# Second attention of a fused block kernel: query turned by a shuffle, scores of a unit in one run, one more causal mask added by VectorE

### What does this kernel compute?

```python
x = x + attn_a(layernorm(x))      # 16 heads, decaying scores, no mask
x = x + ffn(layernorm(x))
x = x + attn_b(layernorm(x))      # the layer of the change
x = x + ffn(layernorm(x))

def attn_b(x):
    q = (x @ wq.T) by heads; k = x @ wk; v = x @ wv      # k, v: one head
    q, k = rope(q), rope(k)      # [even*cos - odd*sin, odd*cos + even*sin]
    scores = q k^T / sqrt(8); scores = -inf where key > query
    return (softmax(scores) @ v) by tokens @ wo.T
```

### What was edited?

Three things change in jobs of kind B. The second query projection is gone: VectorE moves the rows of the first one by 16 within each group of 32 (a shuffle), from PSUM into the tile that held the sine product, and GpSimd does the sine product, ahead of its addition. The scores of a unit are issued for all four heads in a row, and in two-tile units the second tile's four products follow the first tile's four. The two-tile units' mask products are gone from TensorE: VectorE adds the mask to all four diagonal blocks of a chunk in one instruction, so ScalarE now waits for VectorE in every chunk. Some orders move too: `swap_q` comes right behind `rope_cos`, `scale_o` after both; the query's parts are stacked ahead of the key's; the norms' product takes 128 rows.

```diff
@@ aux_steps
-        steps += [(0, "pre_xt", BOTH), (1, "q", BOTH), (2, "q_swapped", BOTH)]
+        steps += [(0, "pre_xt", BOTH), (1, "q", BOTH)]
@@ stack
+                stack_terms(sp, QM, n, 0)
+                stack_terms(sp, QM, n, 1)
                 sp.wait_ge(parts_done[KP], n + 1)
                 sp.dma_start(stacks[KP][n % 2][64:P, 0, :], stacks[KP][n % 2][0:64, 0, :])\
                   .then_inc(stacked[KP][n % 2], 16)
-                stack_terms(sp, QM, n, 0)
-                stack_terms(sp, QM, n, 1)
@@ roped_query
-                pool.wait_ge(aux_emptied, copied(n - 1, "q_swapped"))
-                pool.tensor_tensor(folded[QM][:], folded[QM][:], folded[QP][:], ALU.add).then_inc(roped[QM], 1)
+                pool.wait_ge(aux_emptied, copied(n - 1, "q"))
+                pool.tensor_tensor(rest[0][:], folded[QP][:], w["lifted_sin"], ALU.mult).then_inc(q_step, 1)
+                pool.wait_ge(q_step, n - B + 1)
+                pool.tensor_tensor(folded[QM][:], folded[QM][:], rest[0][:], ALU.add).then_inc(roped[QM], 1)
@@ exponentials
-                if is_touched(n, u):
-                    act.wait_ge(diag_done, touched(n, u, pair))
-                else:
-                    act.wait_ge(scores_done, c + 1)
+                act.wait_ge(diag_done, c + 1)
@@ scores, kind B
-                for i, rows in groups:
-                    last = pe.matmul(slot[:, i * S:i * S + S - kt * P], stacks[KP][buf][rows, 0, kt * P:(kt + 1) * P],
-                                     stacks[QM][buf][rows, quad, kt * P:S], start=True, stop=kt < 2)
-                if kt == 2:
-                    for i, rows in groups:
-                        pe.matmul(slot[:, i * S + 256:i * S + 384], stacks[KP][buf][rows, 0, 3 * P:S],
-                                  stacks[QM][buf][rows, quad, 3 * P:S], start=False, stop=False)
-                    for i, rows in groups:
-                        pe.matmul(slot[:, i * S:i * S + P], mask[:, 0, :], mask[:, 1, :], start=False, stop=False)
-                        last = pe.matmul(slot[:, i * S + 256:i * S + 384], mask[:, 0, :], mask[:, 1, :],
-                                         start=False, stop=True)
-                last.then_inc(scores_done, 1)
+            def scores_b(n, u):
...
+                for j in range(GROUPS):
+                    if j == 2:
+                        slot_free(c + 1)
+                    last = score(j, 0, slice(kt * P, (kt + 1) * P), slice(kt * P, S), kt < 2)
+                    if kt < 2 and j % 2:
+                        last.then_inc(scores_done, 1)
+                if kt == 2:
+                    for j in range(GROUPS):
+                        last = score(j, 256, slice(3 * P, S), slice(3 * P, S), True)
+                        if j % 2:
+                            last.then_inc(scores_done, 1)
@@ diagonal
-                if not is_touched(n, u):
-                    return
...
+                else:
+                    blocks = flat_ap(psum, 1024 * (c % 3), (S, 2), (2 * P, 2), (1, P))
+                    table, op = table_ap("diag_causal", 2, 2), ALU.add
+                dve.tensor_tensor(blocks, blocks, table, op).then_inc(diag_done, 1)
@@ rope of the query
-            def rope_sin(n):
+            def swap_q(n):
                 folded_free([QP], n + 1)
-                filled(n, "q_swapped")
                 if n >= B:
                     dve.wait_ge(roped[QM], n + 1 - B)
-                dve.tensor_tensor(folded[QP][:], aux[:], w["lifted_sin"], ALU.mult).then_inc(aux_emptied, 1)
+                dve.stream_shuffle(folded[QP][:], aux[:], [(i + 16) % 32 for i in range(32)]).then_inc(aux_emptied, 1)
@@ job_b, unit 1
                         take_o(n - 1, 1)
-                        scale_o(n - 1, 1)
                         if nxt:
                             rope_cos(n)
-                    if u == 2 and nxt:
-                        rope_sin(n)
+                            swap_q(n)
+                        scale_o(n - 1, 1)
```

More of the change, by code:

```diff
@@ L71, in job_of_unit @@
     return n, g - unit_base(n)
[L76 to L83, removed]
 BOTH = (0, 1)
@@ L101, in aux_steps @@
         steps = [(0, "pre_xt", BOTH), *whole(1, "q")]
-        if nxt == "B":
-            steps += [(3, "q_swapped", BOTH)]
         return steps + [(4, "wo", BOTH), *whole(5, "v"), *whole(7, "k"), (9, "norms", BOTH),
@@ L151, in build @@
         norm_sum = sb("norm_sum", [P, 2, 32], BF16)
-        mask = sb("mask", [P, 2, P], BF16)
         w_sum = sb("w_sum", [P, P])
@@ L219, in build @@
         parts_done = [sem(f"parts_done_{v}") for v in range(4)]
-        k_step = sem("k_step")
+        k_step, q_step = sem("k_step"), sem("q_step")
         stacked = [[sem(f"stacked_{v}_{i}") for i in range(2)] for v in range(4)]
@@ L244, in xb, with flat_ap @@
             return X[:, b, :, :].rearrange("p t d -> p (t d)")
+        def flat_ap(tensor, offset, *dims):
+            width = int(np.prod(tensor.shape[1:]))
+            return bass.AP(tensor, offset, [[width, P], *[list(d) for d in dims]])
         def copied(n, name):
@@ L532, in _ @@
             sp.dma_start(norm_sum[:], dram["norm_sum"]).then_inc(tables_loaded, 16)
-            sp.dma_start(mask[:], dram["mask"]).then_inc(tables_loaded, 16)
             def stack(n):
@@ L784, in step @@
                         pe.wait_ge(lns["post"]["normed"], n)
-                    elif name in ("q", "k", "q_swapped", "v"):
+                    elif name in ("q", "k", "v"):
                         pe.wait_ge(aux_emptied, copied(n, "pre_xt"))
@@ L788, in step @@
                         pe.wait_ge(squared, n + 1)
-                        pe.wait_ge(tables_loaded, 32)
+                        pe.wait_ge(tables_loaded, 16)
                     elif name == "wo":
@@ L803, in step @@
                         last = pe.transpose(aux[:, c], ln["post"]["normed"][:, t, :], ident)
-                elif name in ("q", "k", "q_swapped"):
-                    weight = {"qA": w["wq_a"], "kA": w_kk[:], "qB": w["wq_b"], "kB": w["wk_b_pair"],
-                              "q_swappedB": w["wq_b_swapped"]}[name + nxt]
+                elif name in ("q", "k"):
+                    weight = {"qA": w["wq_a"], "kA": w_kk[:], "qB": w["wq_b"], "kB": w["wk_b_pair"]}[name + nxt]
                     last = pe.matmul(aux[:, cols], weight, ln["pre"]["xt"][:, pre_cols], start=True, stop=True)
@@ L813, in step @@
                 elif name == "norms":
-                    rows, of_k = (P, 0) if kind_of(n) == "A" else (64, 1)
+                    of_k = 0 if kind_of(n) == "A" else 1
                     pe.matmul(aux[0:32, :], norm_sum[:, 0, :], squares[:, 0, :], start=True, stop=True)
-                    last = pe.matmul(aux[32:64, :], norm_sum[0:rows, of_k, :], squares[0:rows, 1, :],
+                    last = pe.matmul(aux[32:64, :], norm_sum[:, of_k, :], squares[:, 1, :],
                                      start=True, stop=True)
@@ L831, in step, with slot_free @@
                     last.then_inc(aux_filled, 1)
[L833 to L836, removed]
+            def slot_free(c):
                 if c > 2:
@@ L840, in scores, with scores_a @@
                     pe.wait_ge(v_placed, 1)
+            def scores_a(n, u, pair):
+                buf = n % 2
+                c = 2 * (unit_base(n) + u) + pair
+                slot = slots[c % 3]
+                slot_free(c)
                 if u == 0 and pair == 0:
@@ L843, in scores @@
                         pe.wait_ge(stacked[v][buf], stacked_target(v, n))
-                if kind == "A" and u == 1 and pair == 0:
+                if u == 1 and pair == 0:
                     for v in (QP, KM):
@@ L847, in scores @@
                 groups = [(i, slice(32 * (2 * pair + i), 32 * (2 * pair + i) + 32)) for i in range(2)]
[L848 to L852, removed]
-                        for i, rows in groups:
-                            pe.matmul(slot[:, i * S:i * S + edge], stacks[KM][buf][rows, quad, keys],
-                                      stacks[QP][buf][rows, quad, 0:edge], start=True, stop=True)
-                    for i, rows in groups:
-                        last = pe.matmul(slot[:, i * S + edge:(i + 1) * S], stacks[KP][buf][rows, quad, keys],
-                                         stacks[QM][buf][rows, quad, edge:S], start=True, stop=True)
-                    last.then_inc(scores_done, 1)
-                    return
@@ L861, in scores @@
-                quad, kt = u // 3, u % 3
-                for i, rows in groups:
-                    last = pe.matmul(slot[:, i * S:i * S + S - kt * P], stacks[KP][buf][rows, 0, kt * P:(kt + 1) * P],
-                                     stacks[QM][buf][rows, quad, kt * P:S], start=True, stop=kt < 2)
-                if kt == 2:
-                    for i, rows in groups:
-                        pe.matmul(slot[:, i * S + 256:i * S + 384], stacks[KP][buf][rows, 0, 3 * P:S],
```

(79 more changed lines are left out.)

### What did one profiled run look like?

The page is one execution under the profiler, slowest core; times in us unless marked ns, Lnnn a source line. Parts: engine busy times, 40 slices in busy tenths (PEclk is TensorE's granted clock), DMA queues, the critical chain, the costliest instruction groups (busy, mean ns, idle before and its releaser), DMA issues.

```text
span 558.0 us, 11828 instructions
## 1 busy us (share of the span) xinstructions
PE 516.9 (93%) x4649; PEld 210.2 (38%) x4649; DVE 390.0 (70%) x1023; ACT 424.3 (76%) x489; POOL 339.8 (61%) x357
## 2 busy tenths in 40 slices
PE   9799999999999999999999999999999999999874
PEld 7422323333233332332322443534444444444353
DVE  4566887668777687777776677676776858575764
ACT  3489889888898888988887777777686868687720
POOL 5562684666846668467572767677686767383321
PEclk9999999999999999999998999999999999999998
DMA  6830220212202213022001010101010100102000
GB/s 236 264 124 30 77 76 2 87 65 77 77 1 76 77 47 98 10 75 76 2 1 43 1 45 1 43 20 45 20 43 20 34 30 16 50 1 63 1 20 22
DMA packets 30681, 29.26 MB, mean 52 GB/s; under 512 B 3200, under 2 KB 29472, under 8 KB 30496
## 3 DMA queue, kind: packets, MB, share of 16 engines
q1 hardware_dynamic: 29232, 27.42, 15.1%
q10 hardware_dynamic: 1392, 1.05, 0.6%
HBM read 4.86 MB, written 2.10 MB: 12 GB/s over the span
## 4 chain that ended last, share of the span: by engine, by line
PE 63%; DVE 17%; ACT 14%; POOL 3%; issue 2%; DMA 1%; ACTq 0%; DVEq 0%
PE o_bank L895 23%; ACT probs L738 13%; PE aux_bank L807 6%; PE scores L863 5%; DVE scores L974 5%; PE aux_bank L829 3%; PE aux_bank L821 3%; PE aux_bank L826 3%; PE aux_bank L811 3%; PE scores L854 3%; PE scores L857 3%; PE scores L870 2%; PE aux_bank L823 2%; DVE mix_k L1092 2%; PE aux_bank L803 2%
## 5 line engine op out<-in xcount | busy, mean ns | idle before, releaser
L738 ACT ACTIVATE probs<-scores 128x1024 f32<-128x1024 f32 (+1 forms) x448 | 404.8, 967 | 102.7 <-DVE scores L974 95.4
L895 PE MATMUL o_bank<-probs,v_heads 128*32 128x512 f32 x1024 | 137.1, 607 | 2.6 <-DVE o_blocks L1057 1.9
L974 DVE TENSOR_TENSOR scores<-scores,pack_fold 128x256 f32<-128x256 f32 x256 | 104.0, 423 | 44.0 <-PE scores L857 41.1
L895 PE MATMUL o_bank<-probs,v_shared 128*32 128x512 f32 (+3 forms) x1024 | 88.6, 441 | 0.0
L857 PE MATMUL scores<-stack 32*128 32x256 f16 (+3 forms) x512 | 60.0, 298 | 8.4 <-ACT probs L738 5.7
L974 DVE TENSOR_TENSOR scores<-scores,pack_rest 128x256 f32<-128x256 f32 x128 | 50.0, 423 | 10.4 <-PE scores L863 9.3
L621 POOL TENSOR_TENSOR residual<-gated,residual 128x512 f32<-128x512 f32 x15 | 19.2, 1277 | 54.7 <-DVE gated L1101 54.7
L863 PE MATMUL scores<-stack 32*128 32x384 f16 (+2 forms) x384 | 47.5, 331 | 2.8 <-ACT probs L738 2.7
L584 POOL TENSOR_TENSOR parts<-folded,parts 128x512 f16<-128x512 f32 x38 | 44.5, 1171 | 8.3 <-ACT parts L746 5.3
L854 PE MATMUL scores<-stack 32*128 32x256 f16 (+2 forms) x384 | 42.5, 278 | 7.4 <-ACT probs L738 6.6
L514 POOL TENSOR_SCALAR pre_normed<-residual,pre_moments,pre_rstd 128x128 f32<-128x128 f32 x60 | 47.7, 808 | 2.6 <-POOL pre_rstd L602 2.5
(11 more groups left out here) (126 smaller groups left out, 792.4 us busy)
## 6 DMA issues: line engine op xcount, KB each, us to landing
stack<-parts SPq DMA_DIRECT2D x154, 128.0 KB, 2.1
out_dram<-residual SPq DMA_DIRECT2D x7, 256.0 KB, 2.3
pack_rest<-pack_rest_dram SPq DMA_DIRECT2D x1, 1742.0 KB, 9.1
stack<-parts ACTq DMA_DIRECT2D x6, 128.0 KB, 3.2
pack_fold<-pack_fold_dram SPq DMA_DIRECT2D x1, 576.0 KB, 5.2
stack<-stack SPq DMA_DIRECT2D x8, 64.0 KB, 1.9
pack_first<-pack_first_dram SPq DMA_DIRECT2D x1, 272.0 KB, 3.2
residual<-x_dram ACTq DMA_DIRECT2D x1, 256.0 KB, 4.0
```

What stands on the lines that cost most here:

```text
L738: act.activation(dst, src, ACT.Exp, scale=scale / (LIFT * LIFT)).then_inc(exp_done, 1)
L895: last = pe.matmul(o_bank[32 * j:32 * j + 32, q0:S], v, probs[:, g % 4, j, col:col + S - q0], start=first, stop=final and kt == 3)
L974: dve.tensor_tensor(blocks, blocks, table_ap(table, 2), op).then_inc(diag_done, 1)
```

### How long did it take before?

| | |
|---|---|
| median of 3 runs | 561.45 us (559.83 to 562.8) |
| profiled execution | 559.99 us, span 558.0 us |
| TensorE matmul busy | 516.9 us (93%), 4649 instructions |
| VectorE busy | 390.0 us (70%), 1023 instructions |
| ScalarE busy | 424.3 us (76%), 489 instructions |
| GpSimd busy | 339.8 us (61%), 357 instructions |
| granted TensorE clock, mean | 0.994 |

### Faster or slower?

Change in run time: +5.0%.

The kernel after the change takes 588.88 us (median of four runs, 587.99 to 591.1) against 561.3 us, the median of four runs of the kernel before: a ratio of 1.0497 with a 95% interval of 1.0457 to 1.0538. It is 27.6 us slower; the forecast was 550 us, in a range of 538 to 564 us.

A forecast was written before the change was run, and what follows sets the result against it. The limit was to pass from TensorE to VectorE: of 5.0 us per job at most about 2.1 us kept, less 0.7 us for ScalarE's wait, so 1.4 us in each of eight jobs, about 11 us: 550 us, range 538 to 564 us.

The forecast's parts named there:

- the addition: VectorE's mask addition on 512 columns, eight per job: estimated from its query multiply at 0.691 us each, 5.5 us per job.
- the shuffle: VectorE's shuffle in the second attention's query work: taken to cost what the multiply that it replaces did.
- VectorE was to rise from 20.35 to 25.9 us per job: Second attention: eight mask additions per job, 5.5 us, raise VectorE's busy time from 20.35 to about 25.9 us.
- VectorE's wait for the second projection: VectorE's wait for the second query projection, 2.0 us per job (10.0 us in five jobs), was to go away.
- The 28.0 us taken for a job: Length taken for about one job of the second attention; less VectorE's 25.9 us, it left at most about 2.1 us.
- the 0.16 us of issue: Issue time ahead of each chunk's mask products on TensorE, counted in 0.49 us per chunk, 3.9 us per job.
- The step that failed: Second attention: the limit passes from TensorE to VectorE, so of 5.0 us at most about 2.1 us per job are kept.
- 0.7 us, a size with no row behind it: Taken off the gain per job because ScalarE now waits for VectorE's mask in every chunk of the second attention.
- TensorE was to fall from 27.22 to about 22.2 us per job: Second attention: mask products (3.9 us) and second query projection (1.12 us) leave TensorE, about 5.0 us per job.
- The rival that was named: VectorE keeps about 3.5 us of waits per job ahead of the gate: job 29.4 us, time near 572 us; slower: 0.24.

### Why was the prediction wrong?

**The main cause.** Moving the causal mask of the two-tile units (the third unit of each head, with two key tiles) from TensorE to VectorE costs 38.5 us: with that alone put back on TensorE the kernel took 550.36 us against 588.88 us, 0.9794 of the time before. All else in the change gains about 11 us. That 550.36 us lies beside the forecast of 550 us is chance, since the forecast counted on the mask's move.

**What held, and what was misread.** The sizes held: the addition was put at 0.691 us and takes 0.692; the shuffle was put level with the multiply that it replaces and takes 0.733 us; VectorE was to rise from 20.35 to 25.9 us per job and stands at 24.89 us in the 32 us stretch. VectorE's wait for the second projection, 2.0 us per job, was to go; half of it stayed, now ahead of the cosine product, which waits for the first projection (4.9 us in five jobs, 10.0 us before). Two more readings were off, without deciding the sign. The 28.0 us taken for a job are less than the 29.1 us from one job to the next. And the 0.16 us of issue counted with each chunk's mask products is idle time of the weight load: TensorE's last score product starts at 433.04 us, takes 0.22 us and runs on through it.

**The step that failed.** The prediction took the greatest busy time per job as the new limit (28.0 less 25.9 us, 2.1 us to keep), and took off 0.7 us, a size with no row behind it, for ScalarE's wait for VectorE in every chunk. No engine is full after the change. ScalarE's wait ahead of the two-tile exponentials went from 0.5 to 8.7 us per job, of which 5.5 us were given back in the first units (the first key tile of each head); over all units it went from 7.9 to 10.8 us, and a job from 29.1 to 32.4 us. Before, the exponentials of a two-tile unit needed TensorE alone, and VectorE did its side work in that time. After, each of the 24 chunks of a job goes TensorE, VectorE, ScalarE, with only three slots in PSUM for scores: side work (the query's turn, norms, copies) in VectorE's list delays a mask, the mask an exponential, the exponential a slot, and the slot TensorE.

**It is not just the place in the list.** With the two-tile units' additions put ahead of the side work, the one other order that was tried, the kernel took 583.14 us; the wait moved to the first units (1.0 to 6.3 us per job). **Nor just the additions' own time:** cut from 692 to 174 ns each, they left 568.37 us, so 20.5 of the 38.5 us came back, and 18.0 us remained with ScalarE still behind VectorE's list.

**The clock, which the prediction left out.** TensorE was to fall from 27.22 to about 22.2 us per job. It stands at 27.45 us with 27 instructions fewer, because its waits brought its granted clock down. Rows of the changed kernel: stretches of one job (columns: stretch, us, busy us of TensorE, its weight load, VectorE, ScalarE and GpSimd, granted clock, DMA share, GB/s), and the chain of waits where the clock is low (start, us, what):

```profile
446.00:450.00 4.00, 3.10 (x28) 1.49 (x24) 3.33 (x8) 2.66 (x4) 3.90 (x6) 0.90 0.00 0
450.00:456.00 6.00, 6.00 (x44) 1.89 (x44) 3.82 (x8) 3.01 (x4) 4.24 (x4) 0.50 0.05 13
456.00:460.00 4.00, 3.33 (x34) 1.06 (x30) 3.77 (x8) 3.37 (x5) 0.48 (x1) 0.99 0.00 1
```

```profile
449.93 0.50 PE scores L859 x2
450.43 1.44 PE o_bank L899 x16
451.87 1.05 PE aux_bank L790 x4
452.91 0.49 PE scores L859 x8
453.40 0.68 DVE scores L981
...
459.35 0.79 PE o_bank L899 x16
```

In the 6 us at half clock (1.2 of 2.4 GHz) the chain lies on TensorE for the first 3.4 us, and then on VectorE. Sixteen products of the output take 1.44 us there; at full clock, in the same job at 459.35 us, 0.79 us. TensorE had stood idle for 2.1 us at 438.5 us, and twice for 0.4 to 0.5 us at 446 to 450 us, before the clock fell. Such spells add up to 60.5 us from 295 us to the end, against 9.1 us before the change. Behind 300 us 41.2 us of TensorE's work on the chain lies in them; an estimate is that half of that, about 21 us, is lost. With 22 products of zeros per job put where TensorE waits, the clock is back at 0.991 and the time 578.58 us, with half as many 580.85 us: 10.3 us of the loss came back with the clock, and the products of zeros themselves are 5% of that kernel's chain, so the clock's share is hardly smaller. The Trainium skill (TensorE: Matmul & The Clock Gate, HAM oscillation — how this bites in real kernels) tells of a kernel whose TensorE fell to half clock at every wait for a DMA. Here it waited for ScalarE, 2.1 us at most in the job shown, and the clock fell to 0.50 too.

**The two parts seem to hinder each other.** With the query's second projection back (no shuffle) and the mask still on VectorE the kernel took 577.65 us, 11.2 us less: cosine, shuffle and scaling no longer stood together ahead of the third unit's mask. With the mask on TensorE all the rest, shuffle included, gained 11 us; the shuffle alone was not measured there. The score order did not matter: chunk by chunk it took 590.25 us.

**The rival that was named** had the right sign and the wrong reason: it had VectorE keep a wait of 3.5 us per job for TensorE's product ahead of the feed-forward gate. That wait shrank, from 24.4 us in seven waits to 4.7 us in six (310 to 530 us); the loss came in ScalarE's waits, TensorE's waits and the clock.

**Open.** The shares overlap: putting the mask back or shortening the additions raised the clock too (0.947 to 0.998 and to 0.974), and the fill takes TensorE's time while it restores the clock. How the 38.5 us part exactly between VectorE's time, its order and the clock was not settled.

### What carries over to other kernels?

Work moved off the busiest engine is not paid by the free share of the engine that takes it, but by where that engine's list stands when each consumer needs it: count the chunks that now need it and the slots that buffer them. A stage that one engine passes without another is room for the other's side work; give it up, and the waits may only move from unit to unit, as they did in the two orders tried here. And where the emptied engine is TensorE, look at the granted clock: its new waits can make its remaining work slower.

### What was not expected of the hardware?

TensorE with more work was faster: 22 products of zeros per job, added in its waits, took the kernel from 588.88 to 578.58 us and the products of 256 columns from a mean of 470 ns (310 to 530 us) back to 391 ns. Filling with 36 such products per job, in nine units and waits or not, brought the clock to 0.992 and the time to 601.45 us: the clock alone does not pay for work that stands outside the waits.
